# Context and x arrive with features on the rows, without PE's transposes of them, under new order tables

## The diff under test

The host also hands over x_t and ctx_t, in which each group's features lie on the rows. The kernel loads ctx_t straight into cT (in place of cin) and x_t into new buffers xq, and keeps the loads of x as it is for the residual. The steps cT and xT go from PE and ACT; on SP, cT and xT still name the loads of context and x, and a step lt loads xq. The adding of bo to x now waits for the load of x. Seven small loads move from ACT's queue to the end of SP's opening loads. All tables are new: the period goes from 44.18 to 43.53, the waits ahead of the K steps of a group from 49 to 68, now for the first group too.

```diff
-PE_FILL = (13, 12, 12, 12)
-PERIOD = 44.18
+PE_FILL = (18, 18, 16, 16)
+PERIOD = 43.53
 PE_TIME = {
-    "cT": {0: (0,)},
-    "k": {0: (96.87, 67.67, 82.19, 116.05)},
+    "k": {0: (30.28, 0, 14.31, 51.16)},
...
-    "xT": {0: (115.78,)},
...
-    "wo": {1: (207.4,), 2: (239.49,), 3: (271.45,)},
+    "wo": {1: (135.86,), 2: (167.94,), 3: (200.01,)},
...
 SP_TIME = {
-    "cT": {0: (104.14,)},
-    "kr": {1: (125.82,), 2: (137.32,), 3: (159.01,)},
-    "xT": {0: (225.2,)},
-    "st": {0: (281.38,)},
+    "cT": {0: (116.06,)},
+    "kr": {1: (50.03,), 2: (73.03,), 3: (104.56,)},
+    "lt": {0: (127.56,)},
+    "xT": {0: (128.06,)},
+    "st": {0: (202.62,)},
 }
...
+        xq = [sb(f"xq{i}", [128, T]) for i in range(NX)]
...
-        cin = [sb(f"cin{i}", [128, NP, CT]) for i in range(3)]
...
-            e.dma_start(cin[0][:, :, :], c_r[0]).then_inc(l_c[0].sem, 16)
+            e.dma_start(cT[0][:, :, :], t["ctx_t"][0]).then_inc(l_c[0].sem, 16)
...
-            e.dma_start(cin[1][:, :, :], c_r[1]).then_inc(l_c[1].sem, 16)
-            halves = (slice(0, 512), slice(512, 1024))
-            for i, half in enumerate(halves):
+            for i, half in enumerate((slice(0, 512), slice(512, 1024))):
                 e.dma_start(wk0[:, :, half], wk_r[:, :, half]).then_inc(l_wk[i].sem, 16)
+            e.dma_start(cT[1][:, :, :], t["ctx_t"][1]).then_inc(l_c[1].sem, 16)
...
-                elif kind == "cT" and g + 3 < NG:
-                    w.wait_ge(p_ev, ("cT", g, 0, 0))
-                    e.dma_start(cin[g % 3][:, :, :], c_r[g + 3]).then_inc(l_c[g % 3].sem, 16)
+                elif kind == "cT" and g + NC < NG:
+                    w.wait_ge(p_ev, ("k3", g, 0, 0), *[("k", g, 0, i) for i in range(4)], *[("v", g, 0, i) for i in range(6)])
+                    e.dma_start(cT[g % NC][:, :, :], t["ctx_t"][g + NC]).then_inc(l_c[g % NC].sem, 16)
+                elif kind == "lt" and g + NX < NG:
+                    w.wait_ge(p_ev, *[("q0", g, 0, i) for i in range(4)])
+                    e.dma_start(xq[g % NX][:, :], t["x_t"][g + NX]).then_inc(l_xq[g % NX].sem, 16)
...
-                if kind == "cT":
-                    w.wait_ge(l_c[g % 3], g)
-                    for k in range(2):
-                        for p in range(NP):
-                            to_rows(bank, T * k + 128 * p, cin[g % 3][:, p, 128 * k:128 * k + 128],
-                                    k == 1 and p == NP - 1)
-                elif kind == "k":
-                    w.wait_ge(a_ev, ("cT", g, 0, 0))
+                if kind == "k":
+                    w.wait_ge(l_c[g % NC], g)
                     w.wait_ge(l_wk[u // 2], u // 2)
-                    for _ in range(PE_FILL[u] if g else 0):
+                    for _ in range(PE_FILL[u]):
                         e.wait_ge(l_ident.sem, 16)
...
-                elif kind == "xT":
-                    w.wait_ge(l_x[s], g)
-                    for p in range(NP):
-                        to_rows(bank, 128 * p, xin[s][:, p, :], p == NP - 1)
                 elif kind == "q0":
-                    w.wait_ge(a_ev, ("xT", g, 0, 0))
+                    w.wait_ge(l_xq[g % NX], g)
...
+    give("x_t", np.ascontiguousarray(np.asarray(inputs["x"]).reshape(NG, T, C).transpose(0, 2, 1)))
+    give("ctx_t", np.ascontiguousarray(np.asarray(inputs["ctx_2048"]).reshape(NG, T, 2, 128).transpose(0, 3, 2, 1)))
```

More of the change, by code:

```diff
@@ L19 @@
 NS = 3
+NX = 3
 NC = 3
@@ L31 @@
 VCOLS = ((0, 374), (374, 748), (748, 1120))
-PE_FILL = (13, 12, 12, 12)
-PERIOD = 44.18
+PE_FILL = (18, 18, 16, 16)
+PERIOD = 43.53
 PE_TIME = {
-    "cT": {0: (0,)},
-    "k": {0: (96.87, 67.67, 82.19, 116.05)},
-    "v": {0: (89.47, 99.45, 117.77, 107.38, 105.68, 108.86)},
-    "k3": {0: (119.91,)},
-    "xT": {0: (115.78,)},
[L48 to L58, removed]
-    "wo": {1: (207.4,), 2: (239.49,), 3: (271.45,)},
+    "k": {0: (30.28, 0, 14.31, 51.16)},
+    "v": {0: (21.14, 37.8, 49.25, 36.09, 39.27, 41.84)},
+    "k3": {0: (47.45,)},
+    "q0": {0: (71.65, 69.92, 72.95, 66.36)},
+    "s": {0: (76.07, 77.05), 1: (111.9,), 2: (143.36,), 3: (175.94,)},
+    "t": {0: (94.04, 91.9, 96.41, 97.28),
+          1: (130.16, 128.46, 122.67, 127.59),
+          2: (159.58, 162.6, 158.28, 157.84),
+          3: (194.83, 194.17, 193.73, 187.94)},
+    "pv0": {0: (97.82, 98.8)},
+    "wo0": {0: (103.09,)},
+    "xt": {1: (107.55,), 2: (138.01,), 3: (169.65,)},
+    "q": {1: (109.46,), 2: (140.38,), 3: (171.56,)},
+    "pv": {1: (133.46,), 2: (165.14,), 3: (197.91,)},
+    "wo": {1: (135.86,), 2: (167.94,), 3: (200.01,)},
@@ L60 @@
 }
 ACT_TIME = {
[L62 to L80, removed]
+    "k": {0: (34.56, 4.3, 18.1, 53.08)},
+    "v": {0: (25.22, 39.25, 50.7, 37.55, 40.73, 44.78)},
+    "k3": {0: (49.49,)},
+    "q0": {0: (74.13, 70.98, 74.63, 70.11)},
+    "exp": {0: (80.41, 85.19, 87.75, 85.75),
+            1: (120.19, 118.66, 116.45, 120.9),
+            2: (152.96, 153.95, 147.98, 149.19),
+            3: (188.52, 182.87, 185.84, 180.45)},
@@ L81 @@
+    "et": {0: (95.03, 92.53, 97.11, 97.91),
+           1: (130.79, 130.12, 123.35, 128.23),
+           2: (160.7, 163.23, 159.03, 158.54),
+           3: (195.63, 194.86, 194.37, 189.23)},
+    "pv0": {0: (99.49, 100.47)},
+    "x2": {1: (109.06,), 2: (141.94,), 3: (169.29,)},
+    "xt": {1: (108.29,), 2: (139.06,), 3: (170.23,)},
+    "q": {1: (110.14,), 2: (141.13,), 3: (173.37,)},
+    "pv": {1: (134.61,), 2: (166.3,), 3: (199.06,)},
 }
 DVE_TIME = {
-    "add": {0: (148.07, 148.96, 152.37, 153.74)},
@@ L84 @@
[L84 to L101, removed]
+    "add": {0: (77.25, 81.06, 83.78, 79.49)},
+    "max": {0: (78.14, 82.16, 84.55, 80.38),
+            1: (113.05, 115.01, 114.34, 117.07),
+            2: (145.86, 148.79, 144.51, 145.18),
+            3: (181.14, 177.77, 182.49, 177.09)},
@@ new lines @@
+    "sum": {0: (86.87, 85.92, 88.83, 87.95),
+            1: (126.36, 120, 117.74, 122.34),
+            2: (153.84, 154.84, 149.47, 151.71),
+            3: (190.07, 183.75, 186.72, 181.81)},
+    "rcp": {0: (88.63, 86.67, 92.27, 92.07),
+            1: (127.12, 121.47, 119.11, 123.71),
+            2: (154.59, 157.26, 151.51, 153.54),
+            3: (191.43, 185.32, 187.47, 184.43)},
+    "wo0": {0: (106.87,)},
+    "ssq": {1: (109.6,), 2: (142.68,), 3: (174.61,)},
+    "sub": {1: (118.42, 116.38, 115.69, 119.31),
+            2: (150.82, 152.38, 147.21, 148.1),
+            3: (185.52, 180.45, 184.63, 178.44)},
@@ L102 @@
+    "wo": {1: (136.51,), 2: (168.81,), 3: (200.99,)},
 }
 POOL_TIME = {
[L104 to L110, removed]
+    "xb": {0: (33.37,)},
+    "sub": {0: (79.26, 82.91, 85.3, 81.5)},
+    "nrm": {0: (89.03, 86.94, 92.55, 93.59),
+            1: (127.48, 121.74, 119.39, 123.99),
+            2: (155.66, 157.53, 151.78, 154.61),
+            3: (191.71, 187.69, 188.74, 184.7)},
@@ L111 @@
+    "ms": {1: (110.08,), 2: (143.16,), 3: (175.09,)},
 }
 SP_TIME = {
-    "cT": {0: (104.14,)},
-    "kr": {1: (125.82,), 2: (137.32,), 3: (159.01,)},
-    "xT": {0: (225.2,)},
-    "st": {0: (281.38,)},
+    "cT": {0: (116.06,)},
[3 more added lines that the diff above has]
+    "st": {0: (202.62,)},
 }
-ON_ACT = ("xT", "q0", "pv0", "xt", "q", "pv", "cT", "k", "v", "k3")
+ON_ACT = ("q0", "pv0", "xt", "q", "pv", "k", "v", "k3")
 ON_DVE = ("wo0", "wo")
@@ L207, in xattn_kernel @@
         x_r = t["x"].rearrange("(n p b) s c -> n (b s) p c", p=NP, b=2)
-        c_r = t["ctx_2048"].rearrange("(n p b) s c -> n (b s) p c", p=NP, b=2)
         o_r = t["out"].rearrange("(n p b) s c -> n (b s) p c", p=NP, b=2)
@@ L257, in xattn_kernel @@
         l_x = [signal(f"l_x{s}", range(s, NG, NS), 16) for s in range(NS)]
-        l_c = [signal(f"l_c{i}", range(i, NG, 3), 16) for i in range(3)]
+        l_xq = [signal(f"l_xq{i}", range(i, NG, NX), 16) for i in range(NX)]
+        l_c = [signal(f"l_c{i}", range(i, NG, NC), 16) for i in range(NC)]
         s_o = [signal(f"s_o{s}", range(s, NG, NS), 16) for s in range(NS)]
@@ L298, in sync_program @@
                     "(k p) n -> p k n", p=128)).then_inc(l_wvs.sem, 16)
-            e.dma_start(xin[0][:, :, :], x_r[0]).then_inc(l_x[0].sem, 16)
-            e.dma_start(cin[2][:, :, :], c_r[2]).then_inc(l_c[2].sem, 16)
+            e.dma_start(cT[2][:, :, :], t["ctx_t"][2]).then_inc(l_c[2].sem, 16)
+            e.dma_start(xq[0][:, :], t["x_t"][0]).then_inc(l_xq[0].sem, 16)
             e.dma_start(wq0[:, :], t["L0_xattn_Wq"]).then_inc(l_wq.sem, 16)
@@ L310, in sync_program @@
             e.dma_start(wo0[:, :, :], t["L0_xattn_Wo"].rearrange("(j p) n -> p j n", p=128)).then_inc(l_sm.sem, 16)
-            for s in range(1, NS):
+            for i in range(1, NX):
+                e.dma_start(xq[i][:, :], t["x_t"][i]).then_inc(l_xq[i].sem, 16)
+            for s in range(NS):
                 e.dma_start(xin[s][:, :, :], x_r[s]).then_inc(l_x[s].sem, 16)
+            for i, n in enumerate("AB"):
+                row = t[f"L0_xattn_token_indices_{n}"]
```

(22 more changed lines are left out.)

## The program it belongs to

```python
# layer 0
q, k, v = x @ Wq, ctx @ Wk, ctx @ Wv            # 1024 columns each, 16 heads of 64
logits = einsum('bhqd,bhkd->bhqk', q, k) * 64 ** -0.5 + col_bias
x = einsum('bhqk,bhkd->bhqd', softmax(logits), v) @ Wo + bo + x
# layers 1, 2, 3
xn = x * rsqrt(mean(x * x) + 1e-5) * norm_w
q = xn @ wq                                      # 16 heads of 8
k, v = ctx @ wk, ctx @ wv                        # 4 heads of 8
x = x + softmax(q k^T / sqrt(8)) v @ wo
```

## Where the time went without the edit

| what | value |
|---|---|
| median of three runs | 1512.62 us (1507.04 to 1528.77) |
| profiled execution: time, span | 1533.28 us, 1531.4 us |
| PE busy | 1464.2 us, 96% of the span |
| PEld / DVE / ACT / POOL busy | 78% / 70% / 70% / 51% |
| mean granted PE clock | 0.982 of full speed |
| chain that ended last | PE 93%, DVE 3%, issue 2%, ACT 1% |
| DMA, mean over the span | 24 GB/s |

### Profiler output for the unedited kernel

How to read it: one execution, slowest core, us unless ns; L and a number is a source line. 1 busy time by engine, 2 the same in 40 slices (tenths; PEclk the granted TensorE clock), 3 DMA queues, 4 the chain that set the end, 5 groups by cost and what they waited for, 6 DMA issues and landing times.

```text
span 1531.4 us, 56792 instructions
## 1 busy us (share of the span) xinstructions
PE 1464.2 (96%) x23872; PEld 1189.2 (78%) x23872; DVE 1071.4 (70%) x2291; ACT 1077.0 (70%) x2337; POOL 776.7 (51%) x881
## 2 busy tenths in 40 slices
PE   8999999999999999999999999999999999999875
PEld 6777787877788888887878888888878887778654
DVE  1556776776777777776777777777777777667874
ACT  3566776776767777776777777777777777676763
POOL 2344555544554455554555555455555544555543
PEclk9999999999999999999999999999999999999986
DMA  5010000100001000000000000100001010000000
GB/s 142 21 24 22 20 23 24 27 15 21 23 24 26 17 25 21 25 24 24 24 18 20 25 24 25 26 16 23 23 24 24 25 26 15 14 16 17 17 7 8
DMA packets 57451, 36.95 MB, mean 24 GB/s; under 512 B 16880, under 2 KB 56560, under 8 KB 57200
## 3 DMA queue, kind: packets, MB, share of 16 engines
q1 hardware_dynamic: 56304, 33.22, 8.5%
q10 hardware_dynamic: 896, 0.10, 0.0%
HBM read 16.49 MB, written 4.19 MB: 14 GB/s over the span
## 4 chain that ended last, share of the span: by engine, by line
PE 93%; DVE 3%; issue 2%; ACT 1%; SPq 1%; DMA 0%; POOL 0%
PE bank L426 16%; PE bank L476 15%; PE bank L414 15%; PE bank L445 7%; PE bank L494 7%; PE scores L467 7%; PE bank L513 7%; PE bank L485 5%; PE scores L456 4%; PE bank L379 3%; PE bank L519 3%; PE bank L500 3%; PE bank L433 2%; DVE st L676 1%; DVE E L680 1%
## 5 line engine op out<-in xcount | busy, mean ns | idle before, releaser
L363 POOL TENSOR_TENSOR E<-E,st 128x512 f32<-128x512 f32 x512 | 530.5, 1042 | 659.1 <-DVE st L688 657.7
L685 DVE TENSOR_REDUCE st<-E 128x8 f32<-128x512 f32 x512 | 336.3, 667 | 153.4 <-ACT E L593 99.4
L597 ACT COPY E<-bank 128x512 f32<-128x512 f32 x512 | 289.0, 593 | 79.8 <-PE bank L476 77.3
L476 PE MATMUL bank<-ident,E 128*128 128x128 f32 x2048 | 301.1, 282 | 10.9 <-POOL E L363 10.7
L676 DVE TENSOR_REDUCE st<-scores 128x8 f32<-128x512 f32 x384 | 255.2, 672 | 80.3 <-PE scores L467 76.9
L593 ACT ACTIVATE E<-E,inv 128x512 f32<-128x512 f32 x384 | 279.4, 729 | 29.2 <-DVE E L680 28.9
L476 PEld LDWEIGHTS bank<-ident,E 128*128 128x128 f32 x2048 | 239.1, 144 | 76.0 <-POOL E L363 24.6
L426 PE MATMUL bank<-wv,cT 128*128 128x374 f32 (+1 forms) x768 | 271.5, 477 | 0.0
L680 DVE TENSOR_TENSOR E<-scores,st 128x512 f32<-128x512 f32 x384 | 256.2, 681 | 0.1
L414 PE MATMUL bank<-cT,wk 128*128 128x256 f32 x1024 | 248.7, 386 | 1.3 <-ACT cT L542 1.0
L414 PEld LDWEIGHTS bank<-cT,wk 128*128 128x128 f32 x1024 | 188.9, 192 | 35.0 <-ACT E L597 5.6
(11 more groups left out here) (60 smaller groups left out, 1706.8 us busy)
## 6 DMA issues: line engine op xcount, KB each, us to landing
KB<-K SPq DMA_DIRECT2D x1536, 8.0 KB
cin<-in_ctx SPq DMA_DIRECT2D x32, 256.0 KB, 3.2
xin<-in_x SPq DMA_DIRECT2D x32, 128.0 KB, 2.2
out<-xN SPq DMA_DIRECT2D x32, 128.0 KB, 3.0
wk<-in_L_xattn_Wk SPq DMA_DIRECT2D x2, 512.0 KB, 6.7
wv<-in_L_xattn_Wv SPq DMA_DIRECT2D x2, 374.0 KB, 8.3
wq<-in_L_xattn_Wq SPq DMA_DIRECT2D x1, 512.0 KB, 6.8
wo<-in_L_xattn_Wo SPq DMA_DIRECT2D x1, 512.0 KB, 5.4
```

The costliest lines, as they stand in the source:

```text
L363: e.tensor_tensor(E3, E3, wide(stat[s][u][:, 16:24]), ALU.mult).then_inc(g_nrm.sem, 1)
L476: m = e.transpose(bank[:, 128 * k:128 * k + 128], E[s][u][:, 128 * k:128 * k + 128], ident[:, :])
L597: e.copy(E[s][u][:, :], bank_of["t", g, l, u][:, :]).then_inc(a_et.sem, 1)
L685: e.tensor_reduce(stat[s][u][:, 8:16], heads(E[s][u][:, :]), AX, ALU.add).then_inc(d_sum.sem, 1)
```

## Expected

The prediction took PE's own work as the bound nearly everywhere. From 1512.6 us it took 20.5 us for transposes, 2 us for the opening and 3 us for the drain, giving 1487 us, range 1471 to 1509 us.

## Measured

New time over old: 0.9644, so faster.

The changed kernel takes 1464.22 us (median of four runs, 1462.77 to 1465.07) against 1518.32 us for the kernel before (1507.04 to 1528.77): a ratio of 0.9644, 95% interval 0.9566 to 0.9722. In a later session it took 1463.63 us against 1527.27 us, ratio 0.9579 (0.9541 to 0.9617). The kernel before scatters by some 20 us from run to run, the changed one by 3 us.

What follows compares the result with a forecast made beforehand.

Steps and rivals of the forecast that it cites:

- PE bounds the steady part: Between 1000 and 1200 us PE's own work is the bound: busy for 199.17 of 200 us at clock 1.00.
- Six transposes of 0.11 us, 20.5 us over 31 groups: Per group, four context and two x transposes leave PE: 0.66 us a period, 20.5 us in all, on the path.
- 2 us in the opening from the missing copy and transposes: At the start, first K products no longer wait 0.98 us for the context copy; with first groups' transposes gone, 2 us.
- 3 us in the drain from the new tables: In the drain, tables place a group's work about 11 us closer together; 3 us credited, an estimate no row proves.
- The small loads, moved to the end of SP's opening loads, do no harm: At the start, loads last on SP should not hurt: bias ready about 15.3 us, first user at 40.52 us.
- The extra waits on PE's queue are hidden, so they count for nothing: On PE's queue, 19 extra waits a group are taken as hidden behind running matmuls, with no term in the sum.
- The sum took the idle time of before as it stood: Whole run: the sum takes 20.5, 2 and 3 us from 1512.6 us, with no term for less idle PE.
- the price of a bad order that might spread: New order or longer waits leave PE gaps everywhere as between 200 and 400 us: some 3%, about 1527 us; slower 0.05.

## Looking back

### Why the prediction was right in its direction and wrong in its size

The forecast was 1487 us, 1.7% faster, in a range from 1471 to 1509 us. Measured were 1464 us, 3.6% faster, below the range. The main cause of the outcome was not in the sum: **PE starved for its own program in the kernel before, and no longer does.** The kernel before with nothing changed but 25 idle instructions in the first group took 1497.5 us against 1525.9 us, 28.4 us less, about half of the 54 to 64 us (by the session) that the whole change is worth. In the traces, 25.0 us of PE standing idle inside its bursts of small matmuls became 1.9 us.

- *PE bounds the steady part.* Right. It was busy for 97 to 100% there before, for 199.8 of 200 us after.
- *Six transposes of 0.11 us, 20.5 us over 31 groups.* Right in kind, somewhat too large. With no transposes and the old tables, and the starving gone, the kernel took 1482.1 us, where the kernel before with the 25 idle instructions took 1497.5 us: 15.4 us. That run still had 7.0 us of idle PE ahead of its K steps, behind the waits there; without them it is about 22 us, of which the opening and the drain have 7.7 us by the traces. That leaves some 15 us for the 31 groups by the medians and 17 us by the traces (the groups 10.2 us shorter, and the 7.0 us), where the sum had 20.5 us.
- *2 us in the opening from the missing copy and transposes, 3 us in the drain from the new tables.* 4.3 and 3.2 us by the two traces. The drain was sized with no row, and came out by luck: it takes 64.6 us with the old tables and no transposes, and 63.2 and 64.5 us in the two traces of the whole change, so the tables gave some 1 us there at most. What they gave lay in the steady groups, where the sum had nothing for them: 16.0 us, as told below.
- *The small loads, moved to the end of SP's opening loads, do no harm.* Right. Their first user still waited for the scores: it came at 35.17 us, earlier than the 40.52 us of before.
- *The extra waits on PE's queue are hidden, so they count for nothing.* This step failed. In time of their own they were hidden in this order of steps (in the old order, 18 and 16 of them ahead of two K steps cost 25.3 us). But they are instructions, and instructions come in blocks of 256. The waits of the first group move every later block border; the others hold a group at six whole blocks now that the transposes are gone. With the 49 waits of before the changed kernel took 1503.6 us, 39 us more than with 68.
- *The sum took the idle time of before as it stood.* This is the step that failed most: a term of nothing, without a reason, for what fell, in the traces, by 23 us of idle PE and some 8.5 us of lower clock. PE's busy time of 193.91 of 200 us between 200 and 400 us was read as the price of a bad order that might spread. It was a loss that could go. The trace's list of what PE waited for had it by name: 26.7 us ahead of one line, ended by nothing that the profile shows, with falls of the clock behind it. An idle PE on the critical path asks for a cause before any sum.

The parts, by the medians: 1525.9 to 1497.5 us for where the block borders fall, to 1482.1 us without the transposes, to 1463.6 us with the new tables. The first two are of one session and the last two of a later one, in which the kernel before took 1527.3 us. The last 18.4 us are the tables' and the placing of the waits. 16.0 us of it lie in the steady groups by the traces (43.76 to 43.25 us each), and of those 7.0 us are idle PE ahead of the K steps. The other 9 us do not stand in the lists of waits and were not taken apart.

The Trainium skill ("Runtime: NRT & Kernel Launch", section "Instruction fetch mechanics") says that an engine's instructions are refilled in 16 KiB blocks of 256 and that the next page is fetched while the current one runs. The 192 transfers of 16384 bytes and the idle spells at 194 or 195 modulo 256 agree. It also calls the cost of a crossing "mostly hidden". It was not in this kernel, with 25.0 us in 14 spells.

What stays open is why the transfer of a block starts when it does. In the kernel before it began 1.1 us after the start of the burst that needed it, with 25 more idle instructions in the first group it came 6 us ahead of that burst, and at nearly the same place of the border but with another order ahead it came in time as well. So what the 25 instructions cured is shown, and why they cured it is not. SP's many small transfers of K run at the same moment; whether they delay it was not tried.

### What to carry to other kernels

Where many tiny matmuls follow each other, count instructions as well as time: 128 matmuls of 64x64 use up 256 instructions in 2.1 us, and a new block of 256 took 2.6 us here from the start of its transfer to the first matmul out of it. Idle time that the profile puts down to "issue", always at one place in the program modulo 256, was PE waiting for its program here; moving everything by a few idle instructions is a cheap way to see it, and adding or taking away any instruction can make or break it. When a change also alters the instruction count, time a version that changes only the count before crediting the work.

### What the runs showed of the hardware that was not expected

- 25 idle instructions, run once at the start, made a kernel of 1526 us 28 us faster and cut its scatter: 1515 to 1536 us became 1497 to 1499 us.
- An idle spell of 2.12 us in a PE otherwise always busy was followed by the lower clock level (0.58 granted between 137 and 140 us), so that each such spell cost up to 1.7 us more. Not each one brought it: 14 spells, five falls.
- Waits for a semaphore long met cost idle PE where many stand behind short work: 25.3 us over the run for 18 and 16 ahead of two K steps a group, 7.0 us with 12 ahead of each. 19 of them behind 1.89 us of Q products cost none.
